# An eight-core attention and block-diagonal MLP kernel: the order of the opening loads, and the place of two reread tiles

## The chip, the cores and the metric

The kernel runs on one Trainium2 chip, on all 8 cores, which are two dies of four. Each core takes one of the 8 sequences, and no core talks to another. The metric is the device time in microseconds (us) of the slowest core. Engines are named TensorE (PE), VectorE (DVE), ScalarE (ACT), GpSimd (POOL) and SyncE (SP). POOL and SP also issue transfers: POOL those that change the type from float32 to bfloat16, SP the others.

## The reference

```
x: [8, 2048, 4096] float32
h   = layernorm(x)
qkv = h @ Wqkv[4096, 3072] + bqkv;  q, k, v of width 1024
a   = softmax(q @ k^T / 32) @ v
x1  = x + layernorm(a @ Wo[1024, 4096] + bo)
g   = layernorm(x1)[:, perm], as 16 groups of 256
f   = gelu(g @ up[16, 256, 1024]) @ down[16, 1024, 256]
out = x1 + layernorm(f[:, unperm])
```

## The kernel before

A core has 2048 tokens, 16 tiles of 128 tokens. The whole kernel runs in bfloat16 with float32 sums, in four stages: an opening (to 121.7 us on the profiled core), the q, k and v products (to about 691 us), attention with its projection, and the MLP. The change touches the first two stages.

**The opening.** The first half of the tokens, tiles 0 to 7, is normalised, transposed and kept in SBUF as `A11` to `A22` of two units of four tiles. Per tile t:

- POOL loads it in four quarters of 1024 columns, into buffer t % 4 (`load_x`, line 416). From tile 4 on, POOL first waits until tile t - 4 has been transposed out of that buffer.
- DVE takes statistics of each quarter as it lands (`x_stats`, line 1201), merges them (`var1`, line 1207), waits for ACT's reciprocal root (`rstd_1`, lines 989 and 992; DVE's `nmr_1`, line 1212), and normalises in four blocks in place (line 1308).
- PE transposes each block of 1024 columns with 8 matmuls by the identity (`t1`, line 745), into four PSUM buffers, one for each block number.
- ACT copies each block to its place in `A` (`t1_out`, line 998). A block's PSUM buffer is free for the next tile only after this copy.

The opening also makes the part of q that the fast products below leave out: 16 **items**. An item (f, tp) multiplies weight tile f (of 4, loaded whole by `load_w`, line 427) with the token pair tp (tiles 2tp and 2tp + 1), as 32 matmuls of 256 columns (line 771). It waits for its weight tile and for the last ACT copy of tile 2tp + 1. ACT moves its result out with the bias (`item_out`, line 1024), and SP stores it (line 576).

Every engine runs its own list in a fixed order, and an instruction that waits holds up all behind it on that engine. The order is written out by hand, in the same sequence on each engine: PE runs `t1` of tiles 0 to 3, items 0 to 7 (pairs 0 and 1 with all four weight tiles), `t1` of tiles 4 and 5, items 8 and 9, `t1` of tile 6, items 10 and 11, `t1` of tile 7, items 12 to 15. ACT has the matching copies, and `rstd_1` of tiles 4 to 7 set between item results. DVE runs tiles 0 to 7 with the first quarter of the next tile looked at ahead of `nmr_1` (not ahead of tiles 4 and 6), sums of unit 0 (`a_sum`, line 1238, 2.2 us each) behind tile 3, and at the end the rest of the sums of `A` and those of the first weights (`b_sum`, line 1259). POOL issues tiles 0 to 3, weight tiles 0 to 3, tiles 4 to 7, then the first quarters of the k weights.

**The products.** q, k and v come from 44 jobs of 7 products (a Strassen scheme: M4, M5, M1, M2, M3, M7, M6 in this order, 16 matmuls each, line 813). Tiles 8 to 15 are transposed between products: `blocks_after(j, m)` says which blocks (t, b) follow product m of job j. Tiles 12 and 13 were normalised early and stored; after products M4 and M5 of job 19, SP reads them back into `xh` (line 614), and their 8 blocks are transposed near the end of job 19 and in job 20. Job 21 is the first that needs them.

```
if j == 19:
    if m <= M2:
        out += [(14 + m // 2, m % 2 * 2), (14 + m // 2, m % 2 * 2 + 1)]
    else:
        out.append((12, m - M3))
if j == 20 and m == M4:
    out.append((12, 3))
elif j == 20 and m <= M3:
    out.append((13, m - M5))
```

Of the kernel before, what the change touches and what calls it, by code (L numbers as in the profile page):

```python
# [30 lines left out]
M4, M5, M1, M2, M3, M7, M6 = range(7)  # L31

ITEMS = [(_f, _j) for _f in range(4) for _j in range(2)]
ITEMS += [(_f, _j) for _j in (2, 3) for _f in range(4)]
NI = len(ITEMS)
# [24 lines left out]
def blocks_after(j, m):  # L60
    s = j // 2
    out = []
    if m == M5 and j >= 1 and pair_of(j - 1)[0] == "v":
        out.append(("v", j - 1))
    if j % 2 == 1 and 1 <= s <= 4 and M5 <= m <= M3:
        out.append((7 + s, m - M5))
    if j == 19:
        if m <= M2:
            out += [(14 + m // 2, m % 2 * 2), (14 + m // 2, m % 2 * 2 + 1)]
        else:  # L70
            out.append((12, m - M3))
    if j == 20 and m == M4:
        out.append((12, 3))
    elif j == 20 and m <= M3:
        out.append((13, m - M5))
    return out
# [27 lines left out]
def moved(t, b=3):  # L104
    return BLOCKS.index((t, b)) + 1
# [7 lines left out]
def build_program():  # L113
# [177 lines left out]
    with ExitStack() as ctx:  # L291
# [29 lines left out]
        s_tp = sem("t1_made")  # L321
# [83 lines left out]
        with nc.Block() as blk:  # L405

            @blk.gpsimd
            def _(g):
# [17 lines left out]
                def load_w(f):  # L426
                    g.dma_start(out=wr[f][:], in_=wq_h[f]).then_inc(s_w[f].h, 16)
# [11 lines left out]

                for t in range(4):  # L440
                    load_x(t)
                load_w(0)
                load_w(1)
                load_w(2)
                load_w(3)
                for t in range(4, 8):
                    g.wait_ge(s_tp.h, moved(t - 4))
                    load_x(t)
                for q in ("B21", "B22", "B11", "B12"):
# [276 lines left out]
            def _(tn):  # L726
# [90 lines left out]

                for t in range(4):
                    t1(t)
                for n in range(NI):  # L820
                    item(n)
                    if n == 7:
                        t1(4)
                        t1(5)
                    elif n == 9:
                        t1(6)
                    elif n == 11:
                        t1(7)
# [153 lines left out]
            def _(s):  # L982
# [65 lines left out]

                for t in range(4):
                    rstd_1(t)  # L1050
                    t1_out(t)
                for n in range(NI):
                    if n == 7:
                        rstd_1(4)
                    elif n == 9:
                        rstd_1(7)
                    item_out(n)
                    if n == 7:
                        t1_out(4)
                        rstd_1(5)  # L1060
                        t1_out(5)
                        rstd_1(6)
                    elif n == 9:
                        t1_out(6)
                    elif n == 11:
                        t1_out(7)
# [127 lines left out]
            def _(v):  # L1194
# [104 lines left out]
                for t in range(8):  # L1299
                    k = t % 8  # L1300
                    for j in range(0 if t in (0, 4, 6) else 1, 4):
                        x_stats(t, j)
                    var1(t)
                    if t + 1 < 8 and t + 1 not in (4, 6):
                        x_stats(t + 1, 0)
# [11 lines left out]

                v.wait_ge(s_g.h, ITEMS.index((3, 1)) + 1)
                a_sum(0, "S7")
                a_sum(0, "S6")  # L1320
                b_sum(0, "F7")
# [3 lines left out]
                b_sum(0, "F3")  # L1325
                v.wait_ge(s_te.h, moved(7))
                a_sum(1, "S5")
                a_sum(1, "S1")
                a_sum(1, "S2")
                v.wait_ge(s_g.h, NI)  # L1330
# [348 lines left out]
```

## Time and profile before

| | us |
|---|---|
| median of 3 runs (lowest, highest) | 1617.81 (1616.56, 1618.67) |
| the profiled execution's own time | 1613.26 |
| its span (slowest core, core 4) | 1611.7 |
| spans of the other cores | 1599.3 to 1609.1 |
| TensorE busy on core 4 | 1536.9 (95%) |
| VectorE, ScalarE, GpSimd busy | 857.0, 653.1, 205.6 |
| mean granted TensorE clock, core 4 | 0.982 of full speed |

The span runs from the first to the last instruction of a core; the profiled execution's own time is 1.6 us longer. Times of single instructions below are on core 4 and count from the start of its span, unless another core is named. A tile's idle time is that of its engine just ahead of it, with what ended it. A granted clock of 1.00 is 2.4 GHz and one of 0.50 is 1.2 GHz.

### The profile page before, as it was taken

What the parts mean: (1) busy time and instruction counts of PE and PEld (TensorE: products, weight loads), DVE (VectorE), ACT (ScalarE), POOL (GpSimd) and SP (SyncE); (2) the same over time, 40 slices, a digit from 0 to 9 for tenths busy, and PEclk for the clock granted to TensorE, in tenths of its full rate; (3) what the DMA queues carried; (4) which work ended last, traced back from release to release, by engine and by line L of the source; (5) the groups of instructions that cost most, each with busy time, mean ns of one, the idle gap of its engine ahead of it and who ended that gap; (6) DMA issues with size and microseconds to landing.
All of it is one profiled execution on the core that took longest, in us unless ns stands there. A gap on an engine that the chain in (4) does not pass through costs nothing.

```text
span 1611.7 us, 32287 instructions; the slowest of 8 cores (1599.3 to 1611.7 us)
## 1 busy us (share of the span) xinstructions
PE 1536.9 (95%) x12246; PEld 1182.6 (73%) x12288; DVE 857.0 (53%) x1424; ACT 653.1 (41%) x820; POOL 205.6 (13%) x371
## 2 busy tenths in 40 slices
PE   2889999998999999999999999989999999999995
PEld 2778999887888888854444444434688888888884
DVE  6575666674634434331562633727546656655655
ACT  3331322114010111121452443524767777776775
POOL 4100101010101111010010111101001111211110
PEclk8989999999999999999999999999999999999997
DMA  9995798988698885699376994988976668767755
GB/s 140 165 166 88 122 147 156 174 142 147 116 161 117 132 131 92 124 190 171 79 130 114 182 159 82 199 181 253 308 246 173 185 190 173 211 188 197 182 128 212
DMA packets 156070, 260.10 MB, mean 161 GB/s; under 512 B 99760, under 2 KB 107952, under 8 KB 144304
## 3 DMA queue, kind: packets, MB, share of 16 engines
q0 software_dynamic: 42640, 175.13, 58.2%
q1 hardware_dynamic: 113280, 82.90, 20.9%
q8 instruction: 102, 1.67, 0.4%
q14 instruction: 48, 0.39, 0.1%
HBM read 284.21 MB, written 80.74 MB: 226 GB/s over the span
## 4 chain that ended last, share of the span: by engine, by line
PE 84%; DMA 9%; DVE 3%; issue 2%; ACT 1%; POOL 0%; DVEq 0%; POOLq 0%; ACTq 0%; SPq 0%
PE bank L813 31%; PE ps_f L974 14%; PE ps_m L960 14%; PE ps_p L906 9%; PE ps_p L891 7%; PE ps_s L861 6%; DMA xb<-x 4%; DMA x_scr<-u 2%; DMA u<-x 2%; PE ps_g L771 2%; PE ps_t L745 1%; DMA xh<-h_scr 1%; DMA fb<-wk 1%; DVE pb L1434 1%; DVE obl L1588 1%
## 5 line engine op out<-in xcount | busy, mean ns | idle before, releaser
L813 PE MATMUL bank<-A,fb 128*128 128x256 bf16 x2816 | 317.9, 273 | 1.5 <-DVE A L1238 1.5
L813 PEld LDWEIGHTS bank<-A,fb 128*128 128x128 bf16 x2816 | 275.7, 98 | 34.0 <-issue 1.7
L1155 ACT ACTIVATE midT<-ps_m 128x1024 bf16<-128x1024 f32 x256 | 248.0, 1020 | 117.0 <-PE ps_m L960 116.7
L960 PE MATMUL ps_m<-h2T,ud_sb 128*128 128x256 bf16 x2048 | 244.5, 273 | 0.5 <-ACT midT L1155 0.5
L974 PE MATMUL ps_f<-ud_sb,midT 128*128 128x256 bf16 x2048 | 244.3, 273 | 0.0
L813 PE MATMUL bank<-S,fb 128*128 128x256 bf16 x2112 | 242.3, 273 | 1.1 <-ACT sd L1031 1.1
L906 PE MATMUL ps_p<-wo_sb,oT 128*128 128x512 bf16 x1004 | 222.9, 380 | 6.7 <-DVE pb L1434 5.7
L813 PEld LDWEIGHTS bank<-S,fb 128*128 128x128 bf16 x2112 | 205.3, 98 | 24.6 <-issue 1.4
L960 PEld LDWEIGHTS ps_m<-h2T,ud_sb 128*128 128x128 bf16 x2048 | 200.1, 98 | 24.4 <-issue 0.8
L974 PEld LDWEIGHTS ps_f<-ud_sb,midT 128*128 128x128 bf16 x2048 | 200.3, 98 | 23.2
L906 PEld LDWEIGHTS ps_p<-wo_sb,oT 128*128 128x128 bf16 x1024 | 100.2, 98 | 127.4 <-issue 7.3
L1561 DVE CAST f_raw<-ps_f 128x512 bf16<-128x512 f32 x128 | 87.7, 690 | 168.3 <-PE ps_f L974 112.4
L1259 DVE TENSOR_TENSOR fb<-fb,fb 128x2048 bf16<-128x2048 bf16 x110 | 130.3, 1220 | 47.2 <-DMA fb<-wv 17.2
L1405 DVE TENSOR_REDUCE negmax<-ps_s 128x1 f32<-128x2048 f32 x16 | 36.7, 2292 | 144.0 <-PE ps_s L861 144.0
L861 PE MATMUL ps_s<-kT,qT_a 128*128 128x512 bf16 x437 | 97.9, 379 | 0.6
L1031 ACT ACTIVATE sd<-bank 128x256 f32<-128x256 f32 x44 | 16.9, 384 | 183.9 <-PE bank L813 161.2
L1107 ACT ACTIVATE junk<-pb 128x1024 bf16<-128x1024 bf16 x64 | 67.4, 1052 | 57.8 <-DVE pb L1434 55.7
L1568 DVE BATCH_NORM_STATS2 bnst<-f_raw 128x6 f32<-128x512 bf16 x128 | 82.4, 685 | 6.9 <-DVE f_raw L1561 0.5
L1046 ACT ACTIVATE ev<-bank,bias_s 128x256 bf16<-128x256 f32 x36 | 17.1, 474 | 167.7 <-PE bank L813 167.7
L861 PEld LDWEIGHTS ps_s<-kT,qT_a 128*128 128x128 bf16 x448 | 43.8, 98 | 52.1
L998 ACT ACTIVATE A<-ps_t 128x1024 bf16<-128x1024 bf16 x64 | 62.5, 1026 | 42.7 <-PE ps_t L745 42.7
L1092 ACT ACTIVATE probs<-ps_s,nmax 128x2048 bf16<-128x2048 f32 x16 | 31.5, 1967 | 111.5 <-DVE nmax L1408 111.5
(108 smaller groups left out, 1420.2 us busy)
## 6 DMA issues: line engine op xcount, KB each, us to landing
out<-ob POOLq DMA_DIRECT2D x56, 512.0 KB, 4.3
fb<-wk POOLq DMA_DIRECT2D x32, 512.0 KB, 10.7
fb<-wv POOLq DMA_DIRECT2D x32, 512.0 KB, 9.0
x_scr<-u POOLq DMA_DIRECT2D x16, 1024.0 KB, 16.5
xf<-x_scr SPq DMA_DIRECT2D x16, 1024.0 KB, 6.8
ud_sb<-ud_scr SPq DMA_DIRECT2D x16, 1024.0 KB, 20.1
xq<-x_scr POOLq DMA_DIRECT2D x56, 256.0 KB, 5.7
u<-x POOLq DMA_DIRECT2D x13, 1024.0 KB, 13.8
```

The costliest lines, as they stand in the source:

```text
L813: i = tn.matmul(to, b_form(s, m)[:, ct, :], a_form(un, m)[:, ct, :], start=(fresh and ct == 0), stop=(ct == 15), skip_group_check=not fresh)
L861: i = tn.matmul(ps_s[side][:, b * 512:(b + 1) * 512], qT[t][:, dt], kT[dt // 2][:, dt % 2, b * 512:(b + 1) * 512], start=(dt == 0), stop=( ...
L891: i = tn.matmul(bank_ps(r)[:], v_sb[kt // 8][:, d // 2, kt % 8, d % 2 * 128:d % 2 * 128 + 128], attnT[:, kt, :], start=(kt == 0), stop=(kt ...
L906: i = tn.matmul(bank_ps(r)[:], oT[:, dt, (t % 4) * 128:(t % 4 + 1) * 128], wo_sb[cq][:, dt, :], start=(dt == 0), stop=(dt == 7))
L960: i = tn.matmul(ps_m[h][:, mi, :], up_sb[gi][:, kt, mt, :], h2T[:, 2 * gi + kt, :], start=(kt == 0), stop=(kt == 1))
L974: i = tn.matmul(ps_f[gp % 4][:, k, :], midT[gp % 2][:, mt, k * 128:(k + 1) * 128], dn_sb[gi][:, mt, :], start=(mt == 0), stop=(mt == 7))
L998: s.activation(a_at(t, b), ps_t[b if n < 32 else 2 + n % 2][:], AF.Identity).then_inc(s_te.h, 1)
L1107: s.activation(junk[:], pb[t % 2][:, q * 1024:(q + 1) * 1024], AF.Square, accum_out=s2p[:, t % 2, q:q + 1]).then_inc(s_sqa.h, 1)
L1155: s.activation(midT[gg % 2][:, 4 * h:4 * h + 4, :], ps_m[h][:], AF.Gelu).then_inc(s_gel.h, 1)
L1259: v.tensor_tensor(out=b_raw(s, to)[:], in0=b_raw(s, p)[:], in1=b_raw(s, q)[:], op=op).then_inc(s_bf.h, 1)
L1561: v.tensor_copy(f_raw[:, :, gi * 256:(gi + 1) * 256], ps_f[gg % 4][:]).then_inc(s_fe.h, 1)
L1568: a = v.bn_stats(bnst[:, k, q, :], f_raw[:, k, q * 512:(q + 1) * 512])
```

## The change

Five lists are rewritten together.

- POOL's loads come as two token tiles and a weight tile in turn: x0 x1 w0 x2 x3 w1 x4 x5 w2 x6 x7 w3. The waits for a free buffer stand ahead of tiles 4 to 7, as before, and now ahead of w2 and w3 too, which come behind them in POOL's list.
- The items are put in an order that takes weight tiles and token pairs as they come: item 0 is (0,0), items 1 to 3 are (0,1), (1,0), (1,1), items 4 to 8 are (0,2), (1,2), (2,0), (2,1), (2,2), and items 9 to 15 are (0,3), (1,3), (2,3), (3,0), (3,1), (3,2), (3,3).
- PE transposes tiles 0 and 1 ahead of item 0, 2 and 3 behind it, 4 and 5 behind item 3, and 6 and 7 behind item 8. ACT's list matches; `rstd_1` of tiles 4 and 5 now stands behind the result of item 3, that of tile 6 behind the result of item 6, and that of tile 7 behind the result of item 8.
- DVE looks at the first quarter of the next tile from even tiles only, and the last sums are in another order: those of unit 1, then the weights', then `S7` and `S6` of unit 0.
- The four blocks of tile 12 are transposed one product further on: behind M7 and M6 of job 19 and M4 and M5 of job 20. That is two products behind M2, which has the last blocks of tile 15. Tile 13 stays where it was, so that M5 of job 20 now has two blocks behind it.

```diff
--- before.py
+++ after.py
@@ -30,8 +30,9 @@
 
 M4, M5, M1, M2, M3, M7, M6 = range(7)
 
-ITEMS = [(_f, _j) for _f in range(4) for _j in range(2)]
-ITEMS += [(_f, _j) for _j in (2, 3) for _f in range(4)]
+ITEMS = [(0, 0), (0, 1), (1, 0), (1, 1)]
+ITEMS += [(0, 2), (1, 2), (2, 0), (2, 1), (2, 2)]
+ITEMS += [(0, 3), (1, 3), (2, 3), (3, 0), (3, 1), (3, 2), (3, 3)]
 NI = len(ITEMS)
 
 A_ORDER = [("S5", "S1", "S2", "S7", "S6"), ("S5", "S1", "S2", "S7", "S6"),
@@ -67,11 +68,11 @@
     if j == 19:
         if m <= M2:
             out += [(14 + m // 2, m % 2 * 2), (14 + m // 2, m % 2 * 2 + 1)]
-        else:
-            out.append((12, m - M3))
-    if j == 20 and m == M4:
-        out.append((12, 3))
-    elif j == 20 and m <= M3:
+        elif m >= M7:
+            out.append((12, m - M7))
+    if j == 20 and m <= M5:
+        out.append((12, 2 + m))
+    if j == 20 and M5 <= m <= M3:
         out.append((13, m - M5))
     return out
 
@@ -437,15 +438,12 @@
                     g.dma_start(out=xb[t % 2][:], in_=x_h[t * 128:(t + 1) * 128, :]
                                 ).then_inc(s_x8[t % 2].h, 16)
 
-                for t in range(4):
+                for t in range(8):
+                    if t >= 4:
+                        g.wait_ge(s_tp.h, moved(t - 4))
                     load_x(t)
-                load_w(0)
-                load_w(1)
-                load_w(2)
-                load_w(3)
-                for t in range(4, 8):
-                    g.wait_ge(s_tp.h, moved(t - 4))
-                    load_x(t)
+                    if t % 2 == 1:
+                        load_w(t // 2)
                 for q in ("B21", "B22", "B11", "B12"):
                     load_b(0, q)
                 for q in ("B21", "B22", "B11"):
@@ -815,16 +813,18 @@
                                       stop=(ct == 15), skip_group_check=not fresh)
                     i.then_inc(s_pm.h, 1)
 
-                for t in range(4):
-                    t1(t)
+                t1(0)
+                t1(1)
                 for n in range(NI):
                     item(n)
-                    if n == 7:
+                    if n == 0:
+                        t1(2)
+                        t1(3)
+                    elif n == 3:
                         t1(4)
                         t1(5)
-                    elif n == 9:
+                    elif n == 8:
                         t1(6)
-                    elif n == 11:
                         t1(7)
 
                 for j in range(NJ):
@@ -1046,23 +1046,24 @@
                     s.activation(out_at(j, 1, 0), bank_of(j, 1), AF.Identity,
                                  bias=bias_s[:, f:f + 1]).then_inc(s_ja.h, 1)
 
-                for t in range(4):
+                for t in range(2):
                     rstd_1(t)
                     t1_out(t)
                 for n in range(NI):
                     if n == 7:
-                        rstd_1(4)
-                    elif n == 9:
+                        rstd_1(6)
+                    item_out(n)
+                    if n == 0:
+                        for t in (2, 3):
+                            rstd_1(t)
+                            t1_out(t)
+                    elif n == 3:
+                        for t in (4, 5):
+                            rstd_1(t)
+                            t1_out(t)
+                    elif n == 8:
                         rstd_1(7)
-                    item_out(n)
-                    if n == 7:
-                        t1_out(4)
-                        rstd_1(5)
-                        t1_out(5)
-                        rstd_1(6)
-                    elif n == 9:
                         t1_out(6)
-                    elif n == 11:
                         t1_out(7)
 
                 for j in range(NJ):
@@ -1298,10 +1299,10 @@
 
                 for t in range(8):
                     k = t % 8
-                    for j in range(0 if t in (0, 4, 6) else 1, 4):
+                    for j in range(t % 2, 4):
                         x_stats(t, j)
                     var1(t)
-                    if t + 1 < 8 and t + 1 not in (4, 6):
+                    if t % 2 == 0:
                         x_stats(t + 1, 0)
                     nmr_1(t)
                     for b in range(4):
@@ -1315,18 +1316,18 @@
                         a_sum(0, "S1")
                         a_sum(0, "S2")
 
-                v.wait_ge(s_g.h, ITEMS.index((3, 1)) + 1)
-                a_sum(0, "S7")
-                a_sum(0, "S6")
+                v.wait_ge(s_te.h, moved(7))
+                a_sum(1, "S5")
+                a_sum(1, "S1")
+                a_sum(1, "S2")
                 b_sum(0, "F7")
                 b_sum(0, "F4")
                 b_sum(0, "F1")
                 b_sum(0, "F6")
                 b_sum(0, "F3")
-                v.wait_ge(s_te.h, moved(7))
-                a_sum(1, "S5")
-                a_sum(1, "S1")
-                a_sum(1, "S2")
+                v.wait_ge(s_g.h, ITEMS.index((3, 1)) + 1)
+                a_sum(0, "S7")
+                a_sum(0, "S6")
                 v.wait_ge(s_g.h, NI)
                 a_sum(1, "S7")
```

## Rows read from the trace of the kernel before

**Rows 1.** The page: busy time of each engine over the whole span.

```profile
PE 1536.9 (95%) x12246; PEld 1182.6 (73%) x12288; DVE 857.0 (53%) x1424; ACT 653.1 (41%) x820; POOL 205.6 (13%) x371
```

**Rows 2.** The waits of TensorE from 120 to 900 us, by waiter and releaser.

```profile
PE ps_t L745 <- DMA xh<-h_scr: 4.5, 1, 4.5
```

**Rows 3.** TensorE's timeline, opening, core 4: start, length, line, operation, count, idle before.

```profile
18.17 3.38 PE L745 MATMUL ps_t<-ident_sb,xb 128*128 128x128 bf16 x32 [18.17 <-DVE xb L1308]
26.33 3.57 PE L745 MATMUL ps_t<-ident_sb,xb 128*128 128x128 bf16 x32 [4.78 <-DVE xb L1308]
33.59 3.57 PE L745 MATMUL ps_t<-ident_sb,xb 128*128 128x128 bf16 x32 [3.69 <-DVE xb L1308]
40.61 3.57 PE L745 MATMUL ps_t<-ident_sb,xb 128*128 128x128 bf16 x32 [3.44 <-DVE xb L1308]
43.98 28.67 PE L771 MATMUL ps_g<-A,wr 128*128 128x256 bf16 x256
...
80.39 3.57 PE L745 MATMUL ps_t<-ident_sb,xb 128*128 128x128 bf16 x32 [5.04 <-DVE xb L1308]
85.41 9.12 PE L771 MATMUL ps_g<-A,wr 128*128 128x256 bf16 x64 [1.45 <-ACT A L998]
94.37 1.95 PE L745 MATMUL ps_t<-ident_sb,xb 128*128 128x128 bf16 x32
...
103.14 1.95 PE L745 MATMUL ps_t<-ident_sb,xb 128*128 128x128 bf16 x32
107.76 14.13 PE L771 MATMUL ps_g<-A,wr 128*128 128x256 bf16 x128 [2.67 <-ACT A L998]
121.73 1.91 PE L813 MATMUL bank<-A,fb 128*128 128x256 bf16 x16
```

**Rows 4.** Queries of single load lines: issues (first to last start), time to landing.

```profile
L416 POOL DMA_DIRECT2D xb<-x x5: 557/572/587, 3.5 to 5.5; - x5
...
DMA to landing us min/median/max: 10.2/12.7/14.9
...
L416 POOL DMA_DIRECT2D xb<-x x6: 612/633/654, 7.1 to 9.7; - x6
...
DMA to landing us min/median/max: 19.5/21.7/25.2
...
L427 POOL DMA_DIRECT2D wr<-wq x4: 662/675/687, 10.2 to 11.8; - x4
...
DMA to landing us min/median/max: 30.8/39.2/47.8
...
L416 POOL DMA_DIRECT2D xb<-x x4: 535/544/557, 44.7 to 46.3; - x4
...
DMA to landing us min/median/max: 41.0/42.5/44.1
```

**Rows 5.** Timelines of ScalarE (two rows) and VectorE, same stretch and columns.

```profile
78.63 0.29 ACT L989 ACTIVATE lnv<-mv,cst 128x1 f32<-128x1 f32 x1 [0.78 <-DVE mv L1207]
...
103.85 3.77 ACT L998 ACTIVATE A<-ps_t 128x1024 bf16<-128x1024 bf16 x4
...
45.59 6.70 DVE L1238 TENSOR_TENSOR S<-A,A 128x4096 bf16<-128x4096 bf16 x3 [3.87 <-ACT A L998]
```

**Rows 6.** Stretches of 5 us: busy by engine, then TensorE's granted clock, DMA.

```profile
85.00:90.00 5.00, 4.59 (x24) 3.40 (x25) 4.79 (x12) 0.77 (x3) 0.04 (x1) 0.55 1.07 159
105.00:110.00 5.00, 2.33 (x23) 2.03 (x22) 4.32 (x4) 2.62 (x3) 0.00 (x0) 1.00 1.04 182
```

**Rows 7.** TensorE's timeline at the reread tiles: core 4, then core 0.

```profile
381.77 1.01 PE L745 MATMUL ps_t<-ident_sb,xh 128*128 128x128 bf16 x8 [4.54 <-DMA xh<-h_scr]
...
388.40 0.61 PE L745 MATMUL ps_t<-ident_sb,xh 128*128 128x128 bf16 x8
...
381.30 0.61 PE L745 MATMUL ps_t<-ident_sb,xh 128*128 128x128 bf16 x8 [3.72 <-DMA xh<-h_scr]
...
385.68 0.61 PE L745 MATMUL ps_t<-ident_sb,xh 128*128 128x128 bf16 x8
```

## The prediction

> **What bounds the kernel now.** I read the page first. TensorE is busy for 1536.9 of 1611.7 us on the slowest core [rows 1], so a change pays or costs by what it does to TensorE's idle time and to its clock. Then I read the waits of TensorE behind the opening: from 120 to 900 us the largest is one of 4.5 us, for the reread tile [rows 2], and its read is issued behind a product. From the first product on TensorE therefore has no slack to take up a shift: what moves the start of the products moves the end by as much. The first product starts at 121.73 [rows 3], and this is the number to recompute.
>
> TensorE's timeline of the opening comes next [rows 3]. The reader is to see three kinds of cost. First, gaps: 18.2 us before the first tile, 3.4 to 4.8 us before tiles 1 to 3, 5.04 before tile 5, 1.45 and 2.67 before items that wait for an ACT copy. Second, what a gap does to the clock. The two items at 85.41 take 94.37 - 85.41 = 8.96 us, while the last four take (121.73 - 107.76) / 4 = 3.49 us each; so the first item behind the gap of 1.45 cost 5.47. In that stretch the granted clock was 0.55, in the one with the gap of 2.67 it was 1.00 [rows 6]. Third, what works: items 0 to 7 run as one block from 43.98 to 72.65, under which the other loads arrive.
>
> Last the landings [rows 4]. Tile 1 lands at 5.5 + 14.9 = 20.4 us, tile 3 at 9.7 + 25.2 = 34.9, so a token tile takes 7.25 in the queue. Weight tile 0 lands at 10.2 + 30.8 = 41.0 and weight tile 3 at 11.8 + 47.8 = 59.6, so 6.2 each. Tile 7 lands at 46.3 + 44.1 = 90.4, so the later token tiles take (90.4 - 59.6) / 4 = 7.7.
>
> **The chain of a tile.** Three spacings of the trace carry the sum. (a) Between two tiles in direct succession, first transpose to first transpose: 40.61 - 33.59 = 7.02 us; DVE's statistics of three quarters, the root and the normalisation stand in it. (b) From a tile's first transpose to the item that waits for its copies: 85.41 - 80.39 = 5.02. (c) From the start of ACT's root to the first transpose: 80.39 - 78.63 = 1.76 [rows 3, 5].
>
> **The opening, step by step.**
> 1. Tile 0 is unchanged: first transpose at 18.17. Tile 1 no longer has a look ahead at tile 2 in front of its normalisation, so it follows by (a) at 25.2 instead of 26.33. Its copies end at 30.2. Weight tile 0 is now third and lands at 20.4 + 6.2 = 26.6, in time. Item 0 starts at 30.2, behind a gap, and ends at 30.2 + 5.5 = 35.7.
> 2. Tile 2 lands at 26.6 + 7.25 = 33.9. Before, tile 3 landed at 34.9 and was first transposed at 40.61, with half of its statistics still queued; tile 2 now finds DVE free, and I take 4.6 us behind its landing (one quarter's statistics, the merge, the look ahead, the root, the normalisation), so 38.4. Tile 3 follows at 45.4, and its copies are done at 50.4.
> 3. Items 1 to 3 start at 50.4 behind a gap of 1.4: 5.47 + 2 x 3.49 = 12.4, to 62.8. Before, all eight items of this part ran with their clock up. DVE meanwhile forms three sums (6.70 us [rows 5], to 57.1) and takes tile 4's statistics, done by about 62. Tiles 4 and 5 have landed by 55 and 63. They aren't what is late.
> 4. The root of tile 4 stands behind item 3's result on ACT, ready some 0.9 us after the item, at 63.7. By (c) tile 4 is first transposed at 65.5, by (a) tile 5 at 72.5, and by (b) item 4 starts at 77.5.
> 5. Items 4 to 8: 5.47 + 4 x 3.49 = 19.4, to 96.9. Weight tile 2 landed at about 69. Tiles 6 and 7 land by 77 and 84, and wait.
> 6. The root of tile 7 stands behind item 8's result, at 97.8 to 98.5 us, so ACT copies tile 6 from 98.5 to 102.4 (four copies: 3.77 and the step to the next [rows 5]). The copies of tile 7 follow; before, item 12 started 107.76 - 103.85 = 3.91 behind the first of these [rows 3, 5]. Item 9 starts at 106.3.
> 7. Items 9 to 15: 7 x 3.49 = 24.4, to 130.7 with the clock up. The gap before them is 3.4 us. A gap of 2.67 cost nothing, of 3.72 nothing on core 0, of 4.54 some 2.2 on core 4 [rows 3, 7], of 1.45 two; I take half of 2.0. The products start at 131.7.
>
> That is 131.7 - 121.7 = **10.0 us later**. The bounds: if no item ran at the low clock (items 1, 4 and 9), 4 + 1 less, and if tile 2 were no hindrance about 1 less again, so +4; with the penalty at item 9 in full and transposes of tiles 4 and 6 at the low clock, +12.
>
> POOL's new list costs nothing. Its waits end as tiles are transposed: tiles 0 and 1 at 22 and 29 us, tiles 2 and 3 at about 42 and 49, while six loads already issued keep the queue full to about 48, and tiles 4, 5 and w2 behind them to about 69. The number of loads is the same, and DVE does the same work in another order: the first weights' sums, behind tile 7's copies, end at about 120, still ahead of the first product. If they were late, they would be the next wait. SP's stores of the items come in smaller bursts.
>
> One page of the Trainium skill bears on step 7. TensorE: Matmul & The Clock Gate, Part 4: PE-mode transpose, says that the full clock does not engage for transposes. The trace agrees only in part: 32 of them took 3.57 us at 80.39, but 1.95 us at 94.37 and 103.14 [rows 3]. By that rule item 9 would start slow, and the sum would be 1.0 higher.
>
> **The reread tiles.** TensorE waits 4.54 us for `xh` at 381.77. From that transpose to the third, two blocks and two products on, it needs 388.40 - 381.77 = 6.63 us, against 385.68 - 381.30 = 4.38 on core 0, which waited 3.72 and kept its clock [rows 7]. So the stall costs 4.54 + 2.25 = 6.8 us on core 4. SP's read is issued behind M4 and M5 of job 19 as before; its landing does not move against them. One product, 16 x 109 ns = 1.75 us, now runs in the gap: 2.8 us of it remain. The clock's part goes wholly or not at all, 0 to 2.25. The gain lies between 0 (if the read now lands that much later, as M7 frees the next weight load earlier) and 1.75 + 2.25 = 4.0; I take 2.2, near the product alone, as the gap that is left is like those of the opening that were followed by either clock. Tile 13's second block pair behind M5 of job 20 needs the ACT copy of (12,2), a product earlier, so it adds nothing; job 21 gets its last block as far behind the wait as before. So the stall is cut, not removed. **Sum: +10.0 - 2.2 = +7.8 us.** The profiled execution would read 1613.3 + 7.8 = 1621.1; it lies 4.5 us below the median of the runs, and on that median the forecast is 1617.8 + 7.8 = 1625.6.
>
> **Rivals.** About 0.2% (3.2 us) is what a measurement of this kernel can tell from no change.
> - **The loads set the pace, and it is faster.** The mechanism: item 9 starts as soon as tile 7 has landed and is through its chain. Tile 7 lands at 83.9 here; with the 9.1 us that tile 3 needed from 34.9 to item 0 at 43.98 [rows 3, 4], item 9 starts at 93 and the products at 117.4, 4.3 us earlier; with the reread gain 1611.3. For it: TensorE now idles where loads are awaited, and weights that nobody needs yet stand in front. It decides once item 9 starts before 97.3 + 2.2 = 99.5, against my 106.3. Against it: by steps 4 to 6 nothing waits for a landing after tile 3. Two tiles in a row cost 7.02 + 5.02 us with TensorE mostly idle, and pairs of tiles now stand alone at four places, with five items at most between them. Perfetto Trace Analysis in the Trainium skill, Identifying Performance Opportunities, advises to interleave stretches that have different limits, which is what this change does.
> - **It comes out even, within 3.2 us.** If items 1, 4 and 9 keep their clock, the opening costs 4 to 5, and the reread tiles may give back 4.0 on the slowest core: +1, or 1618.8.
> - **The low clock everywhere:** the opening's upper bound and 1.75 from the reread tiles: +10.2, or 1628.0. For it: each pair of tiles leaves gaps of 3 to 4 us.
> - **The reread part doesn't do what it says,** as xh lands later: +10, or 1627.8.
>
> **How the numbers follow.** The forecast has 0.60, the low clock everywhere 0.14, the reread part without effect 0.10, even 0.09, faster 0.07. No case of these besides the faster one passes 0.2% below. The range 1619.5 to 1630.5 holds the forecast, its bounds and the two worse cases, and leaves out most of the even case and the faster one. The chances: faster 0.07, same 0.09, slower 0.84.
>
> **What would show it.** In the profile after: item 0 near 30 us; tile 3 first transposed near 45; items 1 to 3 ending near 63; tiles 4 and 5 at 65.5 and 72.5, released by DVE, which waits for ACT's root, not for a transfer; item 4 near 77.5; item 9 near 106, released by ACT's copy; the first product near 132; a wait of 2.8 us for xh. A first product before 125 us, or an item 9 that waits for a transfer, would prove the sum wrong; a start at 132 with an unchanged end would prove wrong that nothing behind takes up a shift.

## The result, and the profile after

| | before | after |
|---|---|---|
| median of 22 runs each, us | 1615.87 | 1625.67 |
| profiled execution: span of the slowest core, us | 1611.7 | 1625.1 |
| start of the first product, mean over the 8 cores, us | 121.2 | 130.0 |
| the same, lowest and highest core | 119.0, 122.1 | 128.4, 132.7 |

The ratio of after to before is 1.005, with a 95% interval of 1.0037 to 1.0063: 8.1 us slower, between 6.0 and 10.2. Runs in which one die had a lower granted clock and took longer are left out of every ratio here, though not of the medians above, and some milder ones, with two or more cores near a mean clock of 0.97 and a time some 15 to 25 us longer, are still in the ratios and widen their intervals. The start of the first product is the first row of line 811 (813 before) in each core's TensorE timeline, averaged over the cores. It is the finest measure of the opening, and the rest of this text leans on it. In kernels below that share an opening it comes out within 0.7 us (121.0 to 121.7, 130.0 to 130.7, 116.9 to 117.2).

The view of the cores shows that in one profile they lie up to 20 us apart, which is more than what is looked for, so single cores are compared by stage and not by their spans.

```profile
core 1: 1625.1 us, clock 0.981
...
core 4: 1605.7 us, clock 0.990
```

TensorE's timeline of the opening on core 1, the slowest (start, length, line, operation, count, idle time before it and what ended it), answers to [rows 3].

```profile
17.39 3.57 PE L743 MATMUL ps_t<-ident_sb,xb 128*128 128x128 bf16 x32 [17.39 <-DVE xb L1309]
24.50 3.54 PE L743 MATMUL ps_t<-ident_sb,xb 128*128 128x128 bf16 x32 [3.54 <-DVE xb L1309]
29.49 3.65 PE L769 MATMUL ps_g<-A,wr 128*128 128x256 bf16 x32 [1.45 <-ACT A L998]
36.55 2.04 PE L743 MATMUL ps_t<-ident_sb,xb 128*128 128x128 bf16 x32 [3.40 <-DVE xb L1309]
43.55 3.57 PE L743 MATMUL ps_t<-ident_sb,xb 128*128 128x128 bf16 x32 [4.97 <-DVE xb L1309]
48.57 12.24 PE L769 MATMUL ps_g<-A,wr 128*128 128x256 bf16 x96 [1.45 <-ACT A L998]
63.04 1.97 PE L743 MATMUL ps_t<-ident_sb,xb 128*128 128x128 bf16 x32 [2.22 <-DVE xb L1309]
70.04 3.57 PE L743 MATMUL ps_t<-ident_sb,xb 128*128 128x128 bf16 x32 [5.03 <-DVE xb L1309]
75.07 19.62 PE L769 MATMUL ps_g<-A,wr 128*128 128x256 bf16 x160 [1.45 <-ACT A L998]
94.53 1.95 PE L743 MATMUL ps_t<-ident_sb,xb 128*128 128x128 bf16 x32
96.99 0.61 PE L743 MATMUL ps_t<-ident_sb,xb 128*128 128x128 bf16 x8 [0.51 <-DVE xb L1309]
...
103.28 26.17 PE L769 MATMUL ps_g<-A,wr 128*128 128x256 bf16 x224 [3.06 <-ACT A L998]
129.29 1.91 PE L811 MATMUL bank<-A,fb 128*128 128x256 bf16 x16
```

The reader is to see four pairs of transposed tiles, each standing alone: at 17.39 and 24.50, 36.55 and 43.55, 63.04 and 70.04, and 94.53 and 96.99. Each second tile of the first three pairs is 7.0 to 7.1 us behind its first, and each item behind it starts 5.0 us after the second tile's first transpose, the spacings (a) and (b) of the prediction. Between them TensorE is idle. The first product starts at 129.29, 8.4 us later than on the same core before (120.89).

What ended the gap before tile 4 is read on VectorE. In its timeline the columns are the same.

```profile
60.09 0.37 DVE L1208 BATCH_NORM_AGGREGATE mv<-bnst 128x2 f32<-128x48 f32 x1
...
61.96 0.16 DVE L1213 SCALAR_TENSOR_TENSOR nmr<-mv,rstd 128x1 f32<-128x1 f32 x1 [0.37 <-ACT rstd L992]
...
76.48 0.37 DVE L1208 BATCH_NORM_AGGREGATE mv<-bnst 128x2 f32<-128x48 f32 x1
...
88.91 0.16 DVE L1213 SCALAR_TENSOR_TENSOR nmr<-mv,rstd 128x1 f32<-128x1 f32 x1 [10.67 <-ACT rstd L992]
```

Tile 4's statistics were merged by 60.46 and a quarter of tile 5 was looked at, and the row at 61.96 then waited 0.37 us for ScalarE's root, which stands behind item 3's result. So the root came last on this core, but only just. On cores 0, 3, 4 and 5 VectorE did not wait for it at all, as on core 4:

```profile
50.03 6.70 DVE L1239 TENSOR_TENSOR S<-A,A 128x4096 bf16<-128x4096 bf16 x3 [3.86 <-ACT A L998]
56.65 4.84 DVE L1202 BATCH_NORM_STATS2 bnst<-xb 128x6 f32<-128x512 bf16 x8
...
63.02 0.14 DVE L1213 SCALAR_TENSOR_TENSOR nmr<-mv,rstd 128x1 f32<-128x1 f32 x1
```

There VectorE's own list ended the gap: three sums of unit 0 and then tile 4's statistics, which begin only when tile 3 has been copied. Tile 4's first transpose comes 14.0 us behind item 1 on cores 3, 4 and 5, where items 1 to 3 ran at the full clock, and 14.2 to 14.9 us behind it on the others.

For tile 6 the wait for the root is long but costs nothing, as the tile is transposed only behind item 8: its statistics were merged at 76.85, and the row at 88.91 had waited 10.67 us for the root behind item 6's result. No row of VectorE behind tile 3 on this core waits for a load except one of 0.28 us. ScalarE's timeline in the last gap shows the other half.

```profile
95.23 0.29 ACT L989 ACTIVATE lnv<-mv,cst 128x1 f32<-128x1 f32 x1
95.61 0.20 ACT L992 ACTIVATE rstd<-lnv 128x1 f32<-128x1 f32 x1
95.72 7.42 ACT L998 ACTIVATE A<-ps_t 128x1024 bf16<-128x1024 bf16 x8
```

The root of tile 7 ends at 95.8; only then do the eight copies of tiles 6 and 7 begin, in one row of 7.42 us, and item 9 starts behind the last at 103.28.

TensorE's waits over the whole span on core 1 (waiter and releaser, total, times, longest), which answer to [rows 2]:

```profile
PE ps_t L743 <- DVE xb L1309: 37.1, 7, 17.4
...
PE ps_g L769 <- ACT A L998: 7.4, 4, 3.1
PE ps_t L743 <- DMA xh<-h_scr: 2.8, 1, 2.8
```

The wait for xh is 2.8 us. Around it, in the same core's timeline of TensorE (answers to [rows 7]):

```profile
389.34 0.62 PE L743 MATMUL ps_t<-ident_sb,xh 128*128 128x128 bf16 x8 [2.81 <-DMA xh<-h_scr]
...
393.16 0.64 PE L743 MATMUL ps_t<-ident_sb,xh 128*128 128x128 bf16 x8
...
395.39 0.61 PE L743 MATMUL ps_t<-ident_sb,xh 128*128 128x128 bf16 x8
```

From the first transpose of the reread tile to the third it took 6.05 us, where core 0 before took 4.38 behind a longer wait [rows 7]. So the remaining gap of 2.8 us still cost some 1.7 us more on this core. Over the cores the mean wait for xh fell from 3.0 us before (eight waits of 0.9 to 4.5) to 1.15 (four waits of 1.0 to 3.8). But three cores now have a wait that no core had before. On core 3, TensorE:

```profile
392.64 0.61 PE L743 MATMUL ps_t<-ident_sb,xh 128*128 128x128 bf16 x8
396.42 1.01 PE L743 MATMUL ps_t<-ident_sb,xh 128*128 128x128 bf16 x8 [3.17 <-ACT A L998]
```

The block of tile 13 behind M5 of job 20 waited 3.17 us for a ScalarE copy and then ran at the low clock. ScalarE on core 3 at that point:

```profile
394.98 0.39 ACT L1031 ACTIVATE sd<-bank 128x256 f32<-128x256 f32 x1 [4.99 <-DVE ev L1286]
395.26 1.94 ACT L998 ACTIVATE A<-ps_t 128x1024 bf16<-128x1024 bf16 x2
```

Its keep_m4 of job 20 (line 1031) waited 4.99 us for VectorE, and the copy of block (12,2) stands behind it since the change. VectorE on core 3:

```profile
392.13 2.36 DVE L1260 TENSOR_TENSOR fb<-fb,fb 128x2048 bf16<-128x2048 bf16 x2 [9.69 <-DMA fb<-wq]
394.40 0.48 DVE L1286 SCALAR_TENSOR_TENSOR ev<-bank,bias_s,sd 128x256 bf16<-128x256 f32 x1
```

VectorE had waited 9.69 us for a weight load (the last of the four quarters of the next pair of jobs, which POOL issues behind M4 of job 19) before it came to line 1286, which keep_m4 needs. From here on the transposed blocks use two PSUM buffers in turn, so the second block behind M5 can't be written before (12,2) has been copied out. This is the chain: weight load, VectorE's sum, VectorE's output of job 19, keep_m4, the copy of (12,2), the second block behind M5. The waits are 1.2, 3.2 and 1.4 us on cores 0, 3 and 6.

### The profile page after: what moved, and what is told of

Read it like the earlier page. It is cut to its first block, busy times and chain, and to the rows that moved or that the text cites. A ratio compares the mean times of both kernels' runs of the same rounds, so it can differ in the third digit from the quotient of the medians.

```text
span 1625.1 us, 32329 instructions; the slowest of 8 cores (1605.7 to 1625.1 us)
## 1 busy us (share of the span) xinstructions
PE 1544.7 (95%) x12288; PEld 1182.7 (73%) x12288; DVE 858.0 (53%) x1424; ACT 652.7 (40%) x820; POOL 205.9 (13%) x371
## 4 chain that ended last, share of the span: by engine, by line
PE 87%; DMA 7%; DVE 3%; issue 2%; ACT 1%; POOL 0%; DVEq 0%; POOLq 0%; ACTq 0%; SPq 0%
PE bank L811 31%; PE ps_f L974 14%; PE ps_m L960 14%; PE ps_p L906 10%; PE ps_p L891 7%; PE ps_s L861 6%; PE ps_g L769 4%; DMA u<-x 2%; DMA xb<-x 2%; DMA x_scr<-u 1%; PE ps_t L743 1%; DMA xh<-h_scr 1%; DMA fb<-wk 1%; ACT A L998 1%; DVE pb L1435 1%
## 5 line engine op out<-in xcount | busy, mean ns | idle before, releaser
L1156 ACT ACTIVATE midT<-ps_m 128x1024 bf16<-128x1024 f32 x256 | 248.1, 1020 | 116.9 <-PE ps_m L960 116.6
L906 PE MATMUL ps_p<-wo_sb,oT 128*128 128x512 bf16 x1024 | 226.5, 383 | 10.0 <-DVE pb L1435 10.0
```

The source lines that it names most:

```text
L906: i = tn.matmul(bank_ps(r)[:], oT[:, dt, (t % 4) * 128:(t % 4 + 1) * 128], wo_sb[cq][:, dt, :], start=(dt == 0), stop=(dt == 7))
L1156: s.activation(midT[gg % 2][:, 4 * h:4 * h + 4, :], ps_m[h][:], AF.Gelu).then_inc(s_gel.h, 1)
```

## The experiments

All were timed against the kernel before in turn on the same chip. "First product" is the mean over the eight cores of one profiled execution; 121.2 before, 130.0 after.

| experiment | first product, us | ratio to before | 95% interval |
|---|---|---|---|
| opening alone | 130.7 | 1.0068 | 1.0041 to 1.0095 |
| reread tiles alone | 121.7 | 0.9992 | 0.9981 to 1.0004 |
| change, four loads late | 129.8 | 1.0071 | 1.0036 to 1.0106 |
| change, tile 6 early | 125.9 | 1.0026 | 1.0015 to 1.0037 |
| spread order | 117.2 | 0.9991 | 0.9958 to 1.0024 |
| reread tiles, third block kept | 121.0 | 0.9998 | 0.9971 to 1.0024 |
| spread order, third block kept | 116.9 | 0.9961 | 0.9922 to 1.0000 |
| the same, again | 117.2 | 0.9954 | 0.9904 to 1.0005 |
| change, roots early | 128.1 | 1.0053 | 1.0021 to 1.0084 |
| spread order, four loads late | 126.1 | 1.0157 | 1.0115 to 1.0199 |

**Opening alone.** The changed kernel with the old places of tile 12's blocks.

```diff
-        elif m >= M7:
-            out.append((12, m - M7))
-    if j == 20 and m <= M5:
-        out.append((12, 2 + m))
-    if j == 20 and M5 <= m <= M3:
+        else:
+            out.append((12, m - M3))
+    if j == 20 and m == M4:
+        out.append((12, 3))
+    elif j == 20 and m <= M3:
```

> The opening of the change with the reread tiles as before. If the opening is what costs: products start near 130 us as in the changed kernel, +8 to +11 us against the kernel before (ratio 1.005 to 1.007), and the wait for xh of 2 to 4.5 us is back. If the opening only moves a wait that something behind absorbs, or if the reread part is what costs, the ratio is within 0.002 of 1.

The ratio is 1.0068, which is 11.0 us, between 6.6 and 15.3, and the first product starts 9.5 us later. The opening can account for all of the loss. The wait for xh is back on most cores, up to 4.7 us. With the old places two cores wait for a ScalarE copy too, 0.2 and 0.6 us, one block later. The start and the end move together, so no absorption by what lies behind is seen.

**Reread tiles alone.** The kernel before with the new places of tile 12's blocks.

```diff
-        else:
-            out.append((12, m - M3))
-    if j == 20 and m == M4:
-        out.append((12, 3))
-    elif j == 20 and m <= M3:
+        elif m >= M7:
+            out.append((12, m - M7))
+    if j == 20 and m <= M5:
+        out.append((12, 2 + m))
+    if j == 20 and M5 <= m <= M3:
```

> The opening as before, tile 12's blocks one product further on. If the product under the wait is a pure gain: 1.8 to 4 us less (ratio 0.9975 to 0.999), wait for xh under 3 us on every core. Rival: the second block behind M5 of job 20 now needs a copy that stands behind ScalarE's keep_m4 of job 20, which waits for VectorE, which waits for a weight load; then some cores show 1 to 3 us of idle time before that block, and the gain is under 1.5 us.

The ratio is 0.9992: 1.3 us less, from 3.1 less to 0.6 more, so it can't be told from no change. One core still waits 4.0 us for xh, and cores 4 and 7 wait 1.2 and 0.8 us for the ScalarE copy. The waits at the reread tiles come to 1.9 us in the mean of the cores (xh 1.65, copy 0.25), against 3.0 before. The time doesn't decide between the two expectations; the waits for the copy speak for the rival.

**Four loads late.** In the changed kernel, two k quarters of 512 KB are loaded ahead of w2, x6, x7 and w3.

```diff
                     if t % 2 == 1:
                         load_w(t // 2)
-                for q in ("B21", "B22", "B11", "B12"):
+                    if t == 5:
+                        load_b(0, "B21")
+                        load_b(0, "B22")
+                for q in ("B11", "B12"):
```

> The changed kernel with 1 MB of k weights loaded ahead of w2, x6, x7 and w3, so that all four land some 6.5 us later. If the engines' lists set the pace behind tile 3: first product within 1 us of the changed kernel's, ratio to the kernel before 1.004 to 1.006. If the landings set it: first product 6 us later, ratio about 1.009.

The first product starts at 129.8, 0.2 us from the changed kernel's. The ratio's interval is wide and holds both expectations, so the start decides. Core 0's timeline of VectorE shows why nothing moved:

```profile
77.11 2.59 DVE L1205 BATCH_NORM_STATS2 bnst<-xb 128x6 f32<-128x512 bf16 x4 [5.58 <-DMA xb<-x]
...
87.28 0.16 DVE L1216 SCALAR_TENSOR_TENSOR nmr<-mv,rstd 128x1 f32<-128x1 f32 x1 [2.54 <-ACT rstd L995]
```

VectorE now waits 5.58 us for tile 6's load, and is done with its statistics early enough to wait again, 2.54 us for the root. The delay went into a wait that was there already. This holds for w2, x6, x7 and w3, which the edit moved; tiles 4 and 5 were not delayed. TensorE on the same core:

```profile
101.66 27.41 PE L772 MATMUL ps_g<-A,wr 128*128 128x256 bf16 x224 [3.06 <-ACT A L1001]
128.91 1.91 PE L814 MATMUL bank<-A,fb 128*128 128x256 bf16 x16
```

**Tile 6 early.** In the changed kernel, tile 6 is transposed and copied behind item 6, and the roots of tiles 6 and 7 stand ahead.

```diff
-                    elif n == 8:
+                    elif n == 6:
                         t1(6)
+                    elif n == 8:
                         t1(7)
...
-                    if n == 7:
-                        rstd_1(6)
                     item_out(n)
...
-                    elif n == 8:
-                        rstd_1(7)
+                        rstd_1(6)
+                    elif n == 6:
                         t1_out(6)
+                        rstd_1(7)
+                    elif n == 8:
                         t1_out(7)
```

> The changed kernel with tile 6's root ahead of item 4, its transposes and copies behind item 6, and tile 7's root ahead of item 7's result. If the pair of tiles standing alone between items 8 and 9 costs (eight copies of ScalarE in a row): item 9 starts 2 to 4 us earlier than in the changed kernel, ratio 1.003 to 1.004. If tile 7 is late for its load: no change, 1.005.

The first product starts 4.1 us earlier than after, item 9 3.1 us earlier in the mean of the cores, as expected, and the ratio falls to 1.0026, a little below what was expected. TensorE on core 0:

```profile
86.19 1.95 PE L743 MATMUL ps_t<-ident_sb,xb 128*128 128x128 bf16 x32
87.97 7.15 PE L769 MATMUL ps_g<-A,wr 128*128 128x256 bf16 x64
94.96 1.95 PE L743 MATMUL ps_t<-ident_sb,xb 128*128 128x128 bf16 x32
99.58 24.61 PE L769 MATMUL ps_g<-A,wr 128*128 128x256 bf16 x224 [2.67 <-ACT A L999]
124.03 1.91 PE L811 MATMUL bank<-A,fb 128*128 128x256 bf16 x16
```

Tile 6 at 86.19 has no gap before it and the items of 87.97 none behind it, as its copies run under them. Only tile 7 stands alone, and its gap is 2.67 us. The seven items behind it took 24.45 on this core and on four others, so the clock stayed up there, and 26.1 on cores 2, 5 and 6; in the changed kernel they took 25.9 to 26.1 on seven cores and 27.2 on core 7.

**Roots early.** In the changed kernel the roots alone move: tile 4's ahead of item 3's result, tile 6's ahead of item 4's, tile 7's ahead of item 7's.

```diff
-                    if n == 7:
+                    if n == 3:
+                        rstd_1(4)
+                    elif n == 4:
                         rstd_1(6)
+                    elif n == 7:
+                        rstd_1(7)
                     item_out(n)
...
-                        for t in (4, 5):
-                            rstd_1(t)
-                            t1_out(t)
+                        t1_out(4)
+                        rstd_1(5)
+                        t1_out(5)
                     elif n == 8:
-                        rstd_1(7)
                         t1_out(6)
```

> The changed kernel with the roots of tiles 4, 6 and 7 ahead of the results of items 3, 4 and 7 on ScalarE, the transposes where they are. If it is the place of the pair that costs and the root only its last step: tile 4 is transposed 1 us earlier, item 9 starts 1 to 2 us earlier, first product at 128 to 129 us. If the roots are the cause: item 4 and item 9 each move by over 3 us.

The first product starts at 128.1, 2.0 us earlier than after, and item 9 starts 1.9 us earlier. This is within what was expected, but the roots account for less than half of it. Tile 4's first transpose now comes 14.0 us behind item 1 on every core, against 14.0 to 14.9 after: with the root away, VectorE's list sets it, and the gain is 0.3 us in the mean, not 1. From tile 6's first transpose to item 9 it takes 8.29 us instead of 8.76 on core 0. The other 1.1 us come from items 4 to 8, which took 17.5 us on six cores here and on two after, with the same gap ahead of them; nothing shows that the edit did this. So the roots are not the cause of the loss.

**Spread order.** The changed kernel's loads, with tiles 4 to 7 transposed one at a time.

```diff
-ITEMS += [(0, 2), (1, 2), (2, 0), (2, 1), (2, 2)]
-ITEMS += [(0, 3), (1, 3), (2, 3), (3, 0), (3, 1), (3, 2), (3, 3)]
+ITEMS += [(2, 0), (2, 1), (0, 2), (1, 2), (2, 2)]
+ITEMS += [(3, 0), (3, 1), (3, 2), (0, 3), (1, 3), (2, 3), (3, 3)]
...
-                    elif n == 3:
+                    elif n == 2:
                         t1(4)
+                    elif n == 3:
                         t1(5)
-                    elif n == 8:
+                    elif n == 6:
                         t1(6)
+                    elif n == 8:
                         t1(7)
...
-                    if n == 7:
-                        rstd_1(6)
                     item_out(n)
...
+                    elif n == 1:
+                        rstd_1(4)
+                    elif n == 2:
+                        t1_out(4)
                     elif n == 3:
-                        for t in (4, 5):
-                            rstd_1(t)
-                            t1_out(t)
-                    elif n == 8:
-                        rstd_1(7)
+                        rstd_1(5)
+                        t1_out(5)
+                    elif n == 5:
+                        rstd_1(6)
+                    elif n == 6:
                         t1_out(6)
+                    elif n == 7:
+                        rstd_1(7)
+                    elif n == 8:
                         t1_out(7)
...
-                    if t == 3:
+                    if t == 5:
                         v.wait_ge(s_te.h, moved(3))
                         a_sum(0, "S5")
```

> The changed kernel with its tiles 4 to 7 transposed one at a time (behind items 2, 3, 6 and 8), their roots one item ahead, unit 0's sums behind tile 5 on VectorE, and items that need only a weight tile ahead of those that need the new token pair. If the pairs of tiles standing alone were what cost the changed kernel its time, the loads set the pace now: the items end some 24 to 28 us behind the landing of w3 at 90, first product at 115 to 119 us against 121.2 before and 130.0 after, ratio 0.994 to 0.997. If the load order itself is at fault, the first product stays above 125 us.

The first product starts at 117.2: 12.8 us earlier than after with the same loads, and 4.0 earlier than before. TensorE on core 0:

```profile
58.12 1.95 PE L743 MATMUL ps_t<-ident_sb,xb 128*128 128x128 bf16 x32
59.90 3.66 PE L769 MATMUL ps_g<-A,wr 128*128 128x256 bf16 x32
65.78 3.07 PE L743 MATMUL ps_t<-ident_sb,xb 128*128 128x128 bf16 x32 [2.22 <-DVE xb L1316]
68.65 11.21 PE L769 MATMUL ps_g<-A,wr 128*128 128x256 bf16 x96
80.84 1.97 PE L743 MATMUL ps_t<-ident_sb,xb 128*128 128x128 bf16 x32 [0.99 <-DVE xb L1316]
82.65 7.15 PE L769 MATMUL ps_g<-A,wr 128*128 128x256 bf16 x64
89.63 1.95 PE L743 MATMUL ps_t<-ident_sb,xb 128*128 128x128 bf16 x32
91.42 24.62 PE L769 MATMUL ps_g<-A,wr 128*128 128x256 bf16 x224
115.87 1.91 PE L811 MATMUL bank<-A,fb 128*128 128x256 bf16 x16
```

From 68.65 on the only gap on this core is 0.99 us. So the loads' order is not at fault by itself: with the same loads, other lists give an earlier start. The edit moves two things at once, though. It takes the pairs apart, and it puts the 6.7 us of sums of unit 0, which stood ahead of tile 4's statistics on VectorE, behind tile 5. Tile 4 is transposed at 58.12 here, 8.5 us behind item 1 at 49.65, where the sums in their old place held it to 14.0. No run moves the sums alone, so their share isn't known. The start is as expected, the ratio is not: 0.9991 against 0.994 to 0.997, with an interval that holds 1 and also the 4 us of the start, so this run alone doesn't show the kernel to be faster than before.

**Spread order, four loads late.** The same edit as in the changed kernel above, on the spread order.

> The spread order of the opening with the same 1 MB of k weights loaded ahead of w2, x6, x7 and w3 that cost the changed kernel nothing. If the landings set the pace once the lists don't: item 4 waits for w2 and the first product comes 5 to 8 us later than under the spread order (117.2), near 123 to 125 us, ratio 0.999 to 1.002. If the lists still set it: first product within 1 us of 117.2.

The first product starts at 126.1, 8.9 us later than under the spread order, where the same delay cost the changed kernel nothing. Item 4 was expected to wait for w2; it did so on core 3 alone (2.06 us), and the wait that cost came later. VectorE on core 0 waits for tile 6's load in both kernels:

```profile
78.55 1.29 DVE L1212 BATCH_NORM_STATS2 bnst<-xb 128x6 f32<-128x512 bf16 x2 [5.56 <-DMA xb<-x]
```

but here TensorE waits for it too:

```profile
68.03 11.32 PE L772 MATMUL ps_g<-A,wr 128*128 128x256 bf16 x96
87.60 3.57 PE L746 MATMUL ps_t<-ident_sb,xb 128*128 128x128 bf16 x32 [8.24 <-DVE xb L1319]
```

The transposes at 87.60 stand behind 8.24 us without work, and on the other cores such a gap is 5.0 to 7.6 us. The move is 0.9 us above the upper end of what was expected, and two cores make up that much. On cores 4 and 5 the granted clock was 0.81 from 98 to 130 us, where the other six had 1.00:

```profile
98.68 29.58 PE L772 MATMUL ps_g<-A,wr 128*128 128x256 bf16 x224
```

The same seven items took 24.62 us on the other cores. Without these 5 us on two cores of eight the mean start would be some 1.2 us earlier, an estimate from these rows, and the move 7.7 us, within what was expected. The ratio of 1.0157, against 0.999 to 1.002 expected, is more than the start explains (8.9 us of 25). From 130 to 700 us cores 4 and 5 had a granted clock of 0.96, where the others had 1.00, and every timed execution of this kernel has at least two cores with a mean clock of 0.970 or less, so only the start is used. Why this kernel was timed so each time stays open.

**Third block kept.** Tile 12's third block goes behind M6 of job 19, so that its copy is ahead of keep_m4; once on the kernel before, twice on the spread order.

```diff
-        else:
-            out.append((12, m - M3))
+        elif m >= M7:
+            out.append((12, m - M7))
+            if m == M6:
+                out.append((12, 2))
     if j == 20 and m == M4:
         out.append((12, 3))
-    elif j == 20 and m <= M3:
+    if j == 20 and M5 <= m <= M3:
```

> The kernel before with tile 12's first block one product further on, but its third block still in job 19, so that its copy stands ahead of keep_m4 of job 20. If the new wait behind M5 of job 20 comes from that copy: no wait for a ScalarE copy on any core, the wait for xh under 3 us, 2 to 4 us less than before (ratio 0.9975 to 0.999). If it comes from the landing of the second reread tile, the wait stays at that block.

No core waits for a copy any more, and the waits for xh are at most 2.6 us, 0.96 in the mean. So the new wait came from the copy, and not from the landing of the second reread tile. The time can't be told from that of before (0.9998, 0.9971 to 1.0024): the expected gain of 2 to 4 us is neither shown nor excluded.

> The spread order of the opening with the third block kept in job 19. If the two gains add up: 1 us less than the spread order alone, ratio 0.993 to 0.996, and no wait for a ScalarE copy in job 20.

> The spread order with tile 12's third block kept in job 19 once more, to narrow its interval: first product at 115 to 118 us on average over the cores, ratio 0.994 to 0.998. If its first measurement was chance, the interval holds 1 comfortably.

The two measurements of this kernel agree, at 0.9961 and 0.9954, and the first products start at 116.9 and 117.2. Both intervals end at 1. A wait of 0.7 us for a ScalarE copy was left on one core in the first and of 0.3 us in the second, against the expectation of none. It is the best kernel of the study, some 6 to 7 us faster than before by its ratios; that it is faster rests on two intervals that just reach 1, and on a start 4.0 to 4.3 us earlier.

## Why the prediction was right, and where it was not

**The forecast.** The time was forecast at 7.8 us above the median of before, and measured at 8.1, between 6.0 and 10.2, by the ratio. Two terms were too large and cancel in part, so that the two numbers lie so close is partly luck.

**The opening: 10.0 us forecast, 8.8 measured.** The steps stand so on core 1, whose first tile came 0.8 us earlier than the one reckoned with, and in the mean of the eight cores, whose first tile came 0.4 us earlier:

| step | forecast, us | core 1, us | mean, us |
|---|---|---|---|
| 1: item 0 starts | 30.2 | 29.5 | 29.8 |
| 2: tile 3 first transposed | 45.4 | 43.6 | 44.8 |
| 3: items 1 to 3 take | 12.4 | 12.2 | 11.7 |
| 3, 4: from item 1 to tile 4 | 15.1 | 14.5 | 14.3 |
| 4: tile 4, tile 5, item 4 | 65.5, 72.5, 77.5 | 63.0, 70.0, 75.1 | 64.1, 71.2, 76.2 |
| 5: items 4 to 8 take | 19.4 | 19.5 | 18.9 |
| 6: from tile 6 to item 9 | 9.4 | 8.8 | 8.8 |
| 6: item 9 starts | 106.3 | 103.3 | 103.9 |
| 7: items 9 to 15, with the clock's part | 25.4 | 26.0 | 26.1 |

The pairs standing alone, their spacings and the place of each gap came as forecast, and no load waited for behind tile 3 held TensorE up. What is waited for in step 6 is ScalarE's root and its copies.

In step 4 the root was named as the last link; it was so on four cores, by 0.4 to 0.8 us, and on the other four VectorE's list ended last. This made the clock's price at item 1 mis-sized. The sum charged 2.0 us for it, but on cores 3, 4 and 5, where items 1 to 3 took 10.6 us at the full clock, tile 4 came only 0.2 to 0.9 us sooner behind item 1 than elsewhere, as VectorE needs its 14.0 us. So the lower bound, too, gives back more for items 1, 4 and 9 than keeping the clock would.

The other steps were closer. Step 5 charged every core for item 4, and two of eight didn't pay; step 6 was 0.6 too long. Step 2 was near in the mean (tile 2 first transposed at 37.8, forecast 38.4), though it runs from 36.6 to 39.6 over the cores. Step 7 was too low by 0.7. It had halved the clock's price because the traces told both ways; all eight cores paid, 1.5 to 2.7 us against the 24.45 of the spread order.

TensorE: Matmul & The Clock Gate in the Trainium skill, Part 4: PE-mode transpose, would have had the full clock not engage for transposes. The trace after agrees no further than that before: on core 1 the 32 of tile 4 took 1.97 us and those of tile 6 1.95, tile 5's 3.57. Item 9 did start slow, as the prediction had it by that rule, but behind transposes at a granted clock of 1.00 (97 to 103 us on core 1), so that the transposes kept the clock down isn't shown.

**The reread tiles: 2.2 us forecast.** Alone they gave 1.3 us, uncertain by 1.8 either way, which holds both 2.2 and nothing. The step that failed is the sentence that the second block behind M5 of job 20 adds nothing. It looked at the copy of (12,2) and counted its distance in products, but not what stands ahead of that copy in ScalarE's list. The copy had moved behind keep_m4 of job 20, which waits for VectorE, which waits for a weight load. It cost 1.2 to 3.2 us on three cores of eight; with the copy kept ahead of keep_m4 it was gone. The wait for xh did get shorter as forecast, by 1.9 us in the mean to 1.15 (by 1.4, to 1.65, with the reread tiles alone), against 1.75 for one product.

**Nothing behind takes up a shift.** This held within the intervals. The opening alone moved the start by 9.5 us and the end by 11.0, between 6.6 and 15.3; tile 6 early moved the start by 4.7 and the end by 4.2.

**The rivals.** That the loads set the pace was wrong for this kernel, and right for the spread order with the same loads. Perfetto Trace Analysis in the Trainium skill, Identifying Performance Opportunities, advises to interleave stretches with different limits. The trace agrees once the lists are spread (first product at 117.2 against 121.2), and disagrees for the change as it was made (130.0): loads and items were interleaved, but the transposes were put together in pairs, and the sums stood ahead of tile 4. The low clock everywhere did not come in full: items 1 to 3 ran slow on five cores, items 4 to 8 on six, items 9 to 15 on all. That the reread part does nothing lies inside its interval.

**Left open.** Why the slowest core lies up to 20 us above the fastest in one profile was not tried. How much of the first two pairs' cost lies in the pairs and how much in the sums of unit 0 ahead of tile 4 isn't separated; only the last pair was taken apart alone. Whether the spread lists would gain with the loads of before wasn't tried either. Nor is it settled whether the reread tiles with the third block kept are worth anything in time.

## What to carry to other kernels

When loads are put in another order, look first at the place of each short dependent chain in the lists of the engines; here that place set the pace, and the landings did so only once the chains stood well. Put one tile's chain at a time under work that needs nothing new, don't let two chains stand together between two blocks of work, and keep work that nobody needs yet, such as the sums here, from standing ahead of a chain that is awaited. When an instruction is moved past another one on its engine, ask what that other one waits for; here a copy moved behind one instruction inherited a wait for a weight load. To learn whether a load sets the pace, delay it by a known amount and look whether the start of the next stage moves.

## What the runs showed of the hardware that was not expected

Nearly equal gaps left TensorE's clock up or took it down. On core 1 after, the item behind a gap of 1.45 us at 29.49 took 3.65 us for 32 matmuls, on core 4 of the same profile 5.47. On core 1 the transposes of tile 4, behind a gap of 2.22, took 1.97 us, and those of tile 5, behind 5.03, took 3.57. Behind a gap of 2.67 us, on the eight cores of the early tile 6 run, the same seven items took 24.45 us on five cores, as without a gap (91.42 to 115.87 in the spread order), and 26.1 on three. Behind the gap of 3.06 us, on all cores of the changed kernel, they took 25.9 to 27.2. So on one core and another a gap of 1.45 to 3.06 us cost from nothing to 2.7 us, and which it would be could not be foretold from these traces.

A granted clock of 0.81 showed on two cores of a die (4 and 5) from 98 to 130 us in the spread order with four loads late, while cores 6 and 7 of the same die had 1.00. In the same profile the seven items took 29.58 and 24.62 us.
